# VectorE takes a tile's outputs one tile later, behind the low weights of the next tile but one

## The chip, the cores and the metric

One core of one Trainium2 chip runs the whole program. The metric is the device time of one launch in microseconds (us), as the median of several runs; the profile is of one execution, with its own time beside it.

## The reference, cut to what matters

The input x has 64 sequences of 128 tokens with 256 features. The reference applies two gated residual steps:

```python
x = x + tanh(g_xattn[0]) * cross_attention(layernorm(x), ctx)      # 16 heads of 16
probs = softmax((layernorm(x) @ Wg + bg) / 5.0)                    # 8 experts
vals, idx = top_k(probs, 2); gates = vals / (sum(vals) + 1e-9)     # 2 of 8 for each token
h = gelu(layernorm(x) @ W1[e] + b1[e])                             # 256 -> 512
y = sum over the two chosen e of gate[e] * (h @ W2[e] + b2[e])     # 512 -> 256
x = x + tanh(g_ffn[0]) * y
```

The reference computes every expert for every token; only the two chosen ones have a gate that is not zero.

## The kernel before, in words

The kernel has two phases. The first runs attention over 16 groups of four sequences and, two groups behind, the router. GpSimd scatters each normalised row, with its gates and its row number, into a table in device memory, sorted by expert. The second phase runs the chosen experts over that table in 71 tiles of 256 rows (TILES = 64 + 8 - 1). The router's counts fill 67 of them; the last four are dummies that run on a spare block of rows. Tiles 0 to 11 are written out (`last_group` hangs the router's work for the last group, and `late_table` the list of the later tiles, between their steps), tiles 12 to 65 are a loop of six (RING), tiles 66 to 70 are a tail.

Each engine runs its own instruction stream in program order, and they meet in semaphores. All products are made in three passes over a high and a low half, so each operand has a `_hi` and a `_lo` tile. For tile k of the second phase the streams are:

- TensorE (`tile`, L1416): `hidden(k+1)`, 24 matmuls into psX (L1325); `tile_transposed(k+2)` into psW (L1310); `expert_out(k)`, 24 matmuls into psP (L1339). `hidden` waits for the low half of the rows (xe_lo), and for both halves of the weights. `expert_out(k)` waits for h_lo of tile k, and for the outputs of tile k-2 to have left psP.
- ScalarE: `gelu_half(k,0)`, `tile_hi(k+1)` (xe_hi, L704), `gelu_half(k,1)`, `first_weights_hi(k+2)` (w1s_hi, L699). A gelu half is two activations, L715 and L716, for each of two column blocks.
- VectorE (`tile`, L1110): `first_weights(k+2)`, which loads the tile's expert number into a register (L1017), copies the bias column (b1s, L1019) and makes the low half of the weights (w1s_lo, L1021) once ScalarE has made the high half; `h_out(k+1,0)` (h_lo, L1028); `x_out(k+2)` (xe_lo, L1013); `h_out(k+1,1)`; and `y_out(k)`. The last one loads the expert number again (L1034), waits for `expert_out(k)` and for the adds of tile k-2 to have landed, adds the bias out of psP (y, L1038) and multiplies by the gate (L1042, two instructions).
- GpSimd (`add_tile`, L593): two indirect DMAs add tile k's 256 rows into the output (L605). They wait for `y_out(k)`, and where `tile_fence` says so (the expert changes, or the tile is a dummy) for the adds of tile k-1 to have landed.
- SyncE loads the rows of tile k+6 into the ring slot of tile k once tile k's adds have landed.

At the join of the phases (turn t == NG), the first tile's steps stand between the last steps of attention: `first_weights(0, 0)` and `x_out(0, 0)` in unit w = 6, `first_weights(1, 1)` in unit w = 7. TensorE runs `hidden(0)` in w = 7. Steps of VectorE in w = 6 ahead of those two are `residual`, `statistics2`, `turned` and `ranks_out` (L839 to L917).

Of the kernel before, what the change touches and what calls it, by code (L numbers as in the profile page):

```python
# [30 lines left out]
RING = 6  # L31
# [15 lines left out]
def gated_xattn_moe(nc, x, ctx_in, mask, g_xattn, g_ffn, Wq, bq, Wkv, bkv, Wp, bp, Wg, bg, W1, b1, W2, b2, out):  # L47
    NB, S, D = x.shape
    E, _, H = W1.shape
    NG = NB // G  # L50
# [3 lines left out]
    TILES = TOP * N // TR + E - 1  # L54
# [13 lines left out]
    with ExitStack() as stack:  # L68
# [258 lines left out]
        def proj_batch(t, w):  # L327
            n = G * (t - 1) + w // 2
            return n if w % 2 and 0 <= n < NB else None

        def residual_batch(t, w):

            return proj_batch(t, w - 1) if w > 0 else proj_batch(t - 1, UNITS - 1)
# [463 lines left out]
        def _(dve):  # L797
# [13 lines left out]
            def row_max(u):  # L811
                n, hf = u // 2, u % 2
                dve.wait_ge(s_rdy, u + 1)
                dve.tensor_reduce(nm[:, n % 2, 0:NH].rearrange("p (j i) -> p i j", i=STRIPS)[:, 2 * hf:2 * (hf + 1)], psS.rearrange("p i (j k) -> p i j k", k=P), AX_X, ALU.max,  # L814
                                  negate=True).then_inc(nm_rdy, 1)
# [8 lines left out]
            def normalize(n):  # L824

                dve.wait_ge(dve_step, steps[0])
                link(dve.tensor_tensor(o_t[:, :, :, 0:DH], o_t[:, :, :, 0:DH],
                                       rz[:].rearrange("p (j k) -> p j k", j=QUADS).unsqueeze(3).to_broadcast([P, QUADS, STRIPS, DH]), ALU.mult))
                if n >= 2:
                    dve.wait_ge(proj_rdy, n - 1)  # L830
                for c in range(KC):
                    ins = dve.transpose(aT[:, n % 2, c], o_t[:, 2 * c:2 * c + 2, :, 0:DH].rearrange("p h k d -> p k h d"))
                ins.then_inc(aT_rdy, 1)

            def residual(n):
                g, b = n // G, n % G
                dve.wait_ge(proj_rdy, n + 1)
                dve.wait_ge(xb_rdy, g + 1)
                dve.scalar_tensor_tensor(xr[:, g % 3, b], psA[:, 0:D], gate_tanh[:, 0:1], xr[:, g % 3, b], ALU.mult, ALU.add  # L839
                                         ).then_inc(x1_rdy, 1)  # L840

            def statistics2(n):
                g, b = n // G, n % G
                dve.wait_ge(x1_rdy, n + 1)
                mark(dve.bn_stats(stat2[:, b], xr[:, g % 3, b]))
# [162 lines left out]
            def x_out(i, k):  # L1008

                j = i * RING + k  # L1010
                hi = xe_hi[:, k % 2].rearrange("p c n -> p (c n)")
                dve.wait_ge(xh_rdy.handle, xh_rdy.at(j, 1))
                dve.tensor_tensor(xe_lo[:, k % 2].rearrange("p c n -> p (c n)"), psW[:, 0], hi, ALU.subtract).then_inc(xe_ev.handle, 1)  # L1013

            def first_weights(j, s):

                e = dve.value_load(tile_exp[0:1, bass.ds(j, 1)], min_val=0, max_val=E - 1)  # L1017
                dve.wait_ge(h_act.handle, h_act.at(j, -2))
                dve.tensor_copy(b1s[:, s], b1c[:, bass.ds(e, 1), :].rearrange("p e m -> p (e m)"))  # L1019
                dve.wait_ge(hi_copied.handle, hi_copied.at(j, 1))  # L1020
                dve.tensor_tensor(w1s_lo[:, s].rearrange("p c n -> p (c n)"), w1[:, bass.ds(e, 1)].rearrange("p e c n -> p (e c n)"),  # L1021
                                  w1s_hi[:, s].rearrange("p c n -> p (c n)"), ALU.subtract).then_inc(lo_copied.handle, 1)

            def h_out(i, k, q):

                j = i * RING + k
                dve.wait_ge(h_act.handle, h_act.at(j, q + 1))
                dve.tensor_tensor(h_lo[:, k % 2, 2 * q:2 * q + 2], hT[:, 2 * q:2 * q + 2], h_hi[:, k % 2, 2 * q:2 * q + 2],  # L1028
                                  ALU.subtract).then_inc(h_split.handle, 1)

            def y_out(i, k):

                j = i * RING + k
                e = dve.value_load(tile_exp[0:1, bass.ds(j, 1)], min_val=0, max_val=E - 1)  # L1034
                dve.wait_ge(y_rdy.handle, y_rdy.at(j, 1))
                if not isinstance(j, int) or j >= 2:
                    dve.wait_ge(added[k % 2].handle, added[k % 2].at(i, k // 2))
                dve.tensor_tensor(y[:, k % 2], psP[:, k % 2].rearrange("p (a n) -> p a n", a=T),  # L1038
                                  b2_row[:, bass.ds(e, 1)].to_broadcast([P, T, D]), ALU.add).then_inc(y_step.handle, 1)
                dve.wait_ge(y_step.handle, y_step.at(j, 1))  # L1040
                for a in range(T):
                    ins = dve.tensor_scalar(y[:, k % 2, a], y[:, k % 2, a], xt[:, k, a, bass.ds(e + D, 1)], None, ALU.mult)  # L1042
                ins.then_inc(y_ev.handle, 1)
# [8 lines left out]
            for t in TURNS:  # L1052
                ahead, after, tail = t + 1, t + 2, t - 2
                has_ahead, has_after, has_tail = 0 <= ahead < NG, 0 <= after < NG, 0 <= tail < NG
                if t == 0:
                    dve.wait_ge(bvp_rdy, 1)
                    dve.tensor_tensor(bp_row[:], bp_row[:], psA[:, 0:D], ALU.add).then_inc(bp_sum, 1)
                for w in range(UNITS):
                    if w % 2 == 0 and residual_batch(t, w) is not None:
                        residual(residual_batch(t, w))  # L1060
                        statistics2(residual_batch(t, w))
                    if proj_batch(t, w) is not None:
                        normalize(proj_batch(t, w))
                    if 0 <= t < NG:
                        row_max(UNITS * t + w)
                    if tok_batch(t, w) is not None:
                        turned(tok_batch(t, w))
                    if w == 0 and has_tail:
                        moments2(tail)
                    if w == 1 and has_tail:  # L1070
                        normal_x1(tail)
                    if w == 1 and 0 <= tail - 1 < NG:
                        destinations(tail - 1)
                    if w == 1 and tail == NG - KEPT:
                        kept_counts()
                    if w == 3 and t == NG:
                        early_table()
                    if w == 3 and has_tail:
                        logits_out(tail)
                    if w == 4 and has_after:  # L1080
                        statistics(after, range(G // 2))
                    if w == 5 and has_after:
                        statistics(after, range(G // 2, G))
                        moments(after)
                    if w == 5 and has_tail:
                        two_best(tail)
                        picked(tail)
                    if w == 6 and has_tail:
                        ranks_out(tail)
                    if w == 6 and t == NG:  # L1090
                        dve.wait_ge(w1_ld, 16 * E)
                        dve.wait_ge(bias_ld, 32 * E)
                        first_weights(0, 0)
                        x_out(0, 0)
                    if w == 7 and t == NG:
                        first_weights(1, 1)
                    if w == 7 and has_tail:
                        gates(tail)
# [10 lines left out]

            def tile(i, k, between=None):  # L1110
                first_weights(i * RING + k + 2, k % 2)
                h_out(i + (k + 1) // RING, (k + 1) % RING, 0)
                if between is not None:
                    between(0)
                x_out(i + (k + 2) // RING, (k + 2) % RING)
                h_out(i + (k + 1) // RING, (k + 1) % RING, 1)
                if between is not None:
                    between(1)
                y_out(i, k)

            LATE_AT = [(4, 1), (5, 0), (5, 1), (6, 0), (6, 1), (7, 0), (7, 1)]

# [25 lines left out]
            for k in range(TILES % RING):  # L1148
                if k + 2 < TILES % RING:
                    first_weights(TILES - TILES % RING + k + 2, k % 2)  # L1150
                if k + 1 < TILES % RING:
                    h_out(TILES // RING, k + 1, 0)
                if k + 2 < TILES % RING:
                    x_out(TILES // RING, k + 2)
                if k + 1 < TILES % RING:
                    h_out(TILES // RING, k + 1, 1)
                y_out(TILES // RING, k)

        @block.tensor
        def _(pe):  # L1160
# [317 lines left out]
```

## Time and profile before

| | us |
|---|---|
| median of 3 runs | 1074.06 |
| lowest and highest run | 1073.36, 1077.55 |
| the profiled execution | 1071.04 |
| its span, first to last instruction | 1069.3 |
| TensorE busy in it | 1005.8 (94%) |
| VectorE, ScalarE, GpSimd busy | 781.1, 624.7, 583.6 |

The span is what the trace shows; the execution's own time is 1.74 us longer, and the median is 3.02 us above that execution. Busy shares are means over two phases that have different limits. The expert phase begins at 599.7 us of the span.

### The profile page before, as it was taken

How to read it: one execution, taken by the hardware profiler on the slowest of the kernel's cores; microseconds unless marked ns; L12 is line 12 of the kernel's file. 1: busy time of each engine (PE TensorE's matmuls, PEld its weight loads, DVE VectorE, ACT ScalarE, POOL GpSimd, SP SyncE). 2: the span in 40 equal slices, each digit the busy share in tenths (PEclk: the TensorE clock that was granted, in tenths of full speed). 3: DMA queues.
4: the chain of work that ended last, by engine and by line, in shares of the span. 5: the costliest groups of instructions: out<-in, count | busy, mean ns of one | idle time of the engine just before them, and what ended most of it. 6: DMA issues, size and time to landing. Idle time of an engine off the chain costs nothing.

```text
span 1069.3 us, 32439 instructions
## 1 busy us (share of the span) xinstructions
PE 1005.8 (94%) x11469; PEld 853.0 (80%) x11470; DVE 781.1 (73%) x2000; ACT 624.7 (58%) x1190; POOL 583.6 (55%) x453
## 2 busy tenths in 40 slices
PE   2899999999999999999989797999999999999993
PEld 1567777777777777777767697999999999999993
DVE  0257778887789777887778777777777777777772
ACT  1355555545555455554544585677777777777771
POOL 7324456556565555445442357655666566566654
PEclk9999999999999999999988899999999999999997
DMA  5444455545564454535363347554554555554543
GB/s 124 120 117 100 101 167 170 141 112 162 159 171 101 118 147 140 147 85 139 101 186 123 121 76 190 95 88 83 97 84 81 97 85 85 92 86 83 99 72 40
DMA packets 115581, 122.56 MB, mean 115 GB/s; under 512 B 22416, under 2 KB 100880, under 8 KB 115472
## 3 DMA queue, kind: packets, MB, share of 16 engines
q1 hardware_dynamic: 84048, 83.82, 30.2%
q0 software_dynamic: 26592, 36.46, 19.2%
q8 instruction: 74, 1.21, 0.5%
q10 hardware_dynamic: 4832, 0.79, 0.4%
q14 instruction: 35, 0.29, 0.1%
HBM read 56.12 MB, written 47.60 MB: 97 GB/s over the span
## 4 chain that ended last, share of the span: by engine, by line
PE 81%; DVE 7%; DMA 4%; issue 3%; SPq 2%; ACTq 1%; POOL 1%; DVEq 1%; ACT 0%; POOLq 0%
PE psX L1325 16%; PE psP L1339 16%; PE psX L1183 11%; PE psW L1270 5%; PE psP L1206 5%; PE psW L1263 5%; PE psP L1227 5%; PE psW L1279 5%; DMA out<-y,xt 3%; PE psW L1288 3%; PE psW L1310 2%; SPq L397 2%; PE psP L1219 2%; PE psW L1249 2%; PE psX L1190 2%
## 5 line engine op out<-in xcount | busy, mean ns | idle before, releaser
L605 POOL DMA_INDIRECT out<-y,xt x142 | 265.6, 1870 | 170.0 <-DMA out<-y,xt 131.5
L644 ACT ACTIVATE pT<-psX 128x1024 f32<-128x1024 f32 x128 | 130.9, 1023 | 142.1 <-PE psX L1190 142.1
L814 DVE TENSOR_REDUCE nm<-psX 128x8 f32<-128x1024 f32 x128 | 156.5, 1222 | 55.9 <-PE psX L1183 53.0
L715 ACT ACTIVATE hT<-psX,b1s 128x256 f32<-128x256 f32 x284 | 135.4, 477 | 104.6 <-PE psX L1325 104.5
L1325 PE MATMUL psX<-xe_hi,w1s_hi 128*128 128x256 f32 x568 | 162.6, 286 | 12.5 <-DVE xe_lo L1013 10.1
L1339 PE MATMUL psP<-w_hi,h_hi 128*128 x568 | 164.4, 289 | 0.0
L1325 PE MATMUL psX<-xe_hi,w1s_lo 128*128 128x256 f32 x568 | 162.0, 285 | 0.0
L1325 PE MATMUL psX<-xe_lo,w1s_hi 128*128 128x256 f32 x568 | 162.0, 285 | 0.0
L560 POOL DMA_INDIRECT routed_rows<-rows,dest_no x128 | 126.9, 991 | 64.2 <-issue 34.6
L1339 PE MATMUL psP<-w_lo,h_hi 128*128 x568 | 158.9, 280 | 0.0
L1339 PE MATMUL psP<-w_hi,h_lo 128*128 x568 | 158.5, 279 | 0.0
L1183 PEld LDWEIGHTS psX<-k_a,q_a 17*128 17x128 f32 x2048 | 125.3, 187 | 40.0 <-issue 31.4
L1183 PE MATMUL psX<-k_a,q_a 17*128 17x128 f32 x2048 | 150.0, 285 | 5.0 <-DVE nm L814 2.1
L1190 PE MATMUL psX<-q_a,k_a 18*128 18x128 f32 x2048 | 150.1, 285 | 0.1
L716 ACT ACTIVATE h_hi<-psX,b1s 128x256 fp32r<-128x256 f32 x284 | 136.6, 481 | 0.0
L535 POOL TENSOR_SCALAR var_eps<-mv 128x4 f32<-128x4 f32 x32 | 8.5, 267 | 220.3 <-DVE mv L850 116.7
L1190 PEld LDWEIGHTS psX<-q_a,k_a 18*128 18x128 f32 x2048 | 125.3, 187 | 1.6 <-ACT pT L644 0.9
L1028 DVE TENSOR_TENSOR h_lo<-hT,h_hi 128x512 fp32r<-128x512 f32 x142 | 97.7, 688 | 35.7 <-ACT h_hi L716 35.2
L1325 PEld LDWEIGHTS psX<-xe_hi,w1s_hi 128*128 128x128 f32 x568 | 109.9, 193 | 13.8 <-DVE xe_lo L1013 11.1
L1325 PEld LDWEIGHTS psX<-xe_lo,w1s_hi 128*128 128x128 f32 x568 | 110.1, 194 | 0.0
L1325 PEld LDWEIGHTS psX<-xe_hi,w1s_lo 128*128 128x128 f32 x568 | 109.9, 194 | 0.0
L1339 PEld LDWEIGHTS psP<-w_lo,h_hi 128*128 128x128 f32 x568 | 106.9, 188 | 0.0
(181 smaller groups left out, 2112.6 us busy)
## 6 DMA issues: line engine op xcount, KB each, us to landing
xt<-routed_rows SPq DMA_DIRECT2D x71, 272.0 KB, 2.9
cg<-in_ctx SPq DMA_DIRECT2D x16, 512.0 KB
xg<-in_x SPq DMA_DIRECT2D x16, 512.0 KB
k_a<-k_d SPq DMA_DIRECT2D x128, 64.0 KB, 2.4
q_a<-q_d SPq DMA_DIRECT2D x128, 64.0 KB, 2.5
xr<-in_x SPq DMA_DIRECT2D x16, 512.0 KB
out<-xr SPq DMA_DIRECT2D x16, 512.0 KB
q_a<-m_sb SPq DMA_DIRECT2D x256, 2.0 KB
```

Source lines behind the costliest of these rows:

```text
L560: pool.indirect_dma_start(x_rows, bass.IndirectOffsetOnAxis(ap=dest_no[:, g % 2, k, b:b + 1], axis=0), rows[:, g % 2, b, :], None).then_in ...
L605: pool.indirect_dma_start(out, bass.IndirectOffsetOnAxis(ap=xt[:, k, a_, ID:ID + 1].bitcast(U32), axis=0), y[:, k % 2, a_, :], None, compu ...
L644: act.activation(pT[:, s % 3].rearrange("p i j k -> p (i j k)"), psT.rearrange("p i n -> p (i n)"), ACT.Exp).then_inc(p_rdy, 1)
L715: act.activation(hT[:, m], h, ACT.Gelu, bias=b1s[:, k % 2, m:m + 1])
L716: ins = act.activation(h_hi[:, k % 2, m], h, ACT.Gelu, bias=b1s[:, k % 2, m:m + 1])
L814: dve.tensor_reduce(nm[:, n % 2, 0:NH].rearrange("p (j i) -> p i j", i=STRIPS)[:, 2 * hf:2 * (hf + 1)], psS.rearrange("p i (j k) -> p i j ...
L1028: dve.tensor_tensor(h_lo[:, k % 2, 2 * q:2 * q + 2], hT[:, 2 * q:2 * q + 2], h_hi[:, k % 2, 2 * q:2 * q + 2], ALU.subtract).then_inc(h_spl ...
L1183: ins = pe.matmul(psS[:, i, j * P:(j + 1) * P], q_a[row:row + DH + 1, g % 2, j, at], k_a[row:row + DH + 1, g % 2, j, at], start=True, stop ...
L1190: ins = pe.matmul(psT[:, i, j * P:(j + 1) * P], k_a[row:row + DH + 2, gs % 2, j, at], q_a[row:row + DH + 2, gs % 2, j, at], start=True, st ...
L1206: ins = pe.matmul(psO[ROWS * i:ROWS * i + DH + 1, j * P:(j + 1) * P], v_a[:, g % 2, b, QUADS * i + j], pT[:, (2 * n + i // 2) % 3, i % 2, ...
L1325: ins = pe.matmul(bank[2 * s + q][:, (m % 2) * TR:(m % 2 + 1) * TR], w[:, s, c, m * P:(m + 1) * P], xs[:, s, c], start=(c == 0 and n == 0) ...
L1339: ins = pe.matmul(psP[:, k % 2, a * D:(a + 1) * D], hs[:, k % 2, m, a * P:(a + 1) * P], w[:, bass.ds(e, 1), m].rearrange("p e n -> p (e n) ...
```

## The change

VectorE's step `y_out` leaves the end of tile k's block. It now stands in the next tile's block, behind `first_weights` of the tile two ahead. In the join, `first_weights(0, 0)` moves from unit w = 6 to w = 5. The other engines' streams are as they were.

```diff
                     if w == 6 and has_tail:
                         ranks_out(tail)
-                    if w == 6 and t == NG:
+                    if w == 5 and t == NG:
                         dve.wait_ge(w1_ld, 16 * E)
                         dve.wait_ge(bias_ld, 32 * E)
                         first_weights(0, 0)
+                    if w == 6 and t == NG:
                         x_out(0, 0)
                     if w == 7 and t == NG:
                         first_weights(1, 1)
...
             def tile(i, k, between=None):
                 first_weights(i * RING + k + 2, k % 2)
+                if not isinstance(i, int) or i * RING + k > 0:
+                    y_out(i + (k - 1) // RING, (k - 1) % RING)
                 h_out(i + (k + 1) // RING, (k + 1) % RING, 0)
                 if between is not None:
                     between(0)
...
                 h_out(i + (k + 1) // RING, (k + 1) % RING, 1)
                 if between is not None:
                     between(1)
-                y_out(i, k)
...
             for k in range(TILES % RING):
                 if k + 2 < TILES % RING:
                     first_weights(TILES - TILES % RING + k + 2, k % 2)
+                y_out(TILES // RING + (k - 1) // RING, (k - 1) % RING)
                 if k + 1 < TILES % RING:
                     h_out(TILES // RING, k + 1, 0)
...
                     h_out(TILES // RING, k + 1, 1)
-                y_out(TILES // RING, k)
+            y_out(TILES // RING, TILES % RING - 1)
```

## Rows read from the trace of the kernel before

**Rows 1.** The page's part 4: shares of the chain that ended last.
```profile
PE 81%; DVE 7%; DMA 4%; issue 3%; SPq 2%; ACTq 1%; POOL 1%; DVEq 1%; ACT 0%; POOLq 0%
```

**Rows 2.** Windows: stretch, PE, PEld, DVE, ACT, POOL busy, PE clock, DMA share, GB/s.
```profile
640.00:680.00 40.00, 33.65 (x266) 32.83 (x265) 31.53 (x73) 23.28 (x52) 28.39 (x19) 0.96 0.64 153
680.00:1000.00 320.00, 320.00 (x2713) 320.00 (x2712) 240.98 (x418) 238.74 (x523) 196.03 (x105) 1.00 0.53 88
```

**Rows 3.** Waits, 590 to 680 us: total us, times, longest.
```profile
PE psX L1325 <- DVE xe_lo L1013: 10.1, 5, 3.7
```

**Rows 4.** Timeline, TensorE: start, duration, operation, [idle before, releaser].
```profile
599.72 0.44 PE L1325 MATMUL psX<-xe_hi,w1s_hi 128*128 128x256 f32 x1 [3.71 <-DVE xe_lo L1013]
...
608.10 0.35 PE L1325 MATMUL psX<-xe_hi,w1s_hi 128*128 128x256 f32 x1 [2.45 <-ACT h_hi L716]
...
667.97 0.43 PE L1325 MATMUL psX<-xe_hi,w1s_hi 128*128 128x256 f32 x1 [2.19 <-DVE xe_lo L1013]
```

**Rows 5.** Chain that ended last, 660 to 690 us: start, duration, what.
```profile
667.97 4.63 PE psX L1325 x24
...
675.87 2.87 PE psX L1325 x24
```

**Rows 6.** Windows, one microsecond within the first of these two.
```profile
669.00:670.00 1.00, 1.00 (x7) 1.00 (x6) 0.33 (x3) 0.00 (x0) 0.83 (x1) 0.50 0.62 47
```

**Rows 7.** Timeline, VectorE, the join of the phases.
```profile
594.02 0.19 DVE L898 TENSOR_TENSOR pick<-one 128x32 bf16<-128x32 f32 x1
594.65 0.48 DVE L839 SCALAR_TENSOR_TENSOR xr<-psP,gate_tanh,xr 128x256 f32<-128x256 f32 x1 [0.44 <-PE psP L1227]
...
596.59 0.16 DVE L917 TENSOR_TENSOR base<-base,psW 128x8 f32<-128x8 f32 x1
597.69 0.17 DVE L1019 COPY b1s<-b1c 128x4 f32 x1 [0.94 <-issue]
...
598.98 0.68 DVE L1013 TENSOR_TENSOR xe_lo<-psW,xe_hi 128x512 fp32r<-128x512 f32 x1
```

**Rows 8.** Timeline, VectorE, the tiles that carry the last group's work.
```profile
640.41 0.17 DVE L1019 COPY b1s<-b1c 128x4 f32 x1 [0.28 <-issue]
...
647.63 0.17 DVE L1019 COPY b1s<-b1c 128x4 f32 x1 [0.28 <-issue]
...
655.49 0.17 DVE L1019 COPY b1s<-b1c 128x4 f32 x1 [0.22 <-issue]
...
661.81 0.69 DVE L1038 TENSOR_TENSOR y<-psP,b_row 128x512 f32<-128x512 f32 x1 [1.05 <-issue]
...
664.13 0.17 DVE L1019 COPY b1s<-b1c 128x4 f32 x1 [0.64 <-issue]
```

**Rows 9.** Timeline, one tile of the steady loop, all engines.
```profile
904.17 0.62 DVE L1042 TENSOR_SCALAR y<-y,xt 128x256 f32<-128x256 f32 x2
...
905.67 1.56 POOL L605 DMA_INDIRECT out<-y,xt  x1 [1.87 <-DMA out<-y,xt]
...
907.46 0.68 DVE L1013 TENSOR_TENSOR xe_lo<-psW,xe_hi 128x512 fp32r<-128x512 f32 x1
...
908.32 1.08 ACT L699 ACTIVATE w1s_hi<-w 128x1024 fp32r x1
...
909.03 0.28 PE L1325 MATMUL psX<-xe_hi,w1s_hi 128*128 128x256 f32 x1
...
909.42 0.69 DVE L1038 TENSOR_TENSOR y<-psP,b_row 128x512 f32<-128x512 f32 x1 [0.24 <-PE psP L1339]
```

**Rows 10.** Timeline of the end, VectorE and GpSimd; the last line from the chain.
```profile
1028.30 1.22 DVE L1021 TENSOR_TENSOR w1s_lo<-w,w1s_hi 128x1024 fp32r<-128x1024 f32 x1
...
1028.60 2.35 POOL L605 DMA_INDIRECT out<-y,xt  x1 [1.99 <-DMA out<-y,xt]
...
1063.94 1.56 POOL L605 DMA_INDIRECT out<-y,xt  x1 [0.30 <-issue]
...
1031.26 3.80 DMA out<-y,xt
```

## The prediction

> **What bounds the kernel now.** I read the chain of waits first. TensorE holds 81% of it, VectorE 7%, DMA 4% [rows 1]. Next come the windows, because a mean over two phases says little: from 680 to 1000 us TensorE is busy without a gap, and VectorE only 241 of 320 us, while from 640 to 680 us TensorE has 6.35 us of idle time and VectorE 31.5 us of work in 40 [rows 2]. So the steady loop belongs to TensorE; what VectorE can give back lies outside it. The waits say where: between 590 and 680 us the first layer waited five times, 10.1 us in all, for xe_lo, the low half of the rows, which VectorE makes [rows 3]. One of the five is the very first, 3.71 us [rows 4], so four others share 6.4 us. They lie in the tiles in which VectorE also does the router's work for the last group and the list of the later tiles. A sixth stall, 2.45 us before the second tile, hangs on work that follows the first tile's matmuls [rows 4]. Last I read the end. TensorE's work is over well before the span ends, and the chain there runs over GpSimd's adds: the add issued at 1028.60 us started as soon as VectorE's outputs were there, and behind it come dummies that wait for one another's landing, down to the last issue at 1063.94 [rows 10].
>
> **Steady loop, 54 tiles and the tail: nothing on TensorE.** Put the start of a tile's first-layer matmuls at 0 (909.03). ScalarE's high weights for two tiles on are ready at 908.32 + 1.08 = 909.40, so at 0.37; y_out starts now at 0.39 [rows 9]. In the changed stream the subtraction for the low weights stands first and can begin only at about 0.4 to 0.5. It takes 1.22 us [rows 10], and y_out follows it. A row may start a little before the one ahead has ended, so I take 1.15 us by which y starts later than before. After that the stream holds the same work as before up to xe_lo: the two steps are only exchanged. Now xe_lo ends at 908.14, 0.89 us before TensorE needs it [rows 9]. I expect it a little sooner, because the time that the sequencer spends on the register load falls into a wait. The 0.89 us covers this edit; if the cover went, each of 57 tiles would pay the excess. The low weights themselves come earlier. Behind the delayed y_out are queued GpSimd's adds, and behind them the loads of the ring six tiles on and the outputs two tiles on. An add begins 0.88 us after the gate multiplication ends (904.79 to 905.67) and y has two tiles, 12.3 us, before its buffer is wanted, so 1.15 us is hidden there. Bounds for this part: 0 and, if half the cover of 0.89 us were overrun after all, +0.5 us for each of a few tiles with an expert change, say +3; I take 0, since the row nearest to it shows TensorE with no gap at all.
>
> **The join: -0.5 us.** Now VectorE ends the picks at 594.02, idles 0.44 us for TensorE, does the steps of w = 6 up to 596.59, then loads the register, copies the bias (597.69), subtracts the weights and reaches x_out at 598.98 [rows 7]. From 596.59 to 597.69 are 1.10 us, and 1.29 from there to x_out. With the weights moved ahead, the bias copy starts at 594.02 + 1.10 = 595.12, the next step at 596.41. That is 1.76 later than 594.65, so the last step of w = 6 starts at 598.35, and x_out 0.16 later, at 598.51. It gains 0.47: the former idle time and a little overlap, not the 2.3 us of the moved step, as VectorE is full here. Ends: 0 if the load can't overlap, 2.3 if the delayed residual cost nothing and all of it ran under other work; the rows are near to 0.5. TensorE's first layer starts that much sooner, and what follows hangs on it.
>
> **Tiles with the last group's work: -1.4 us.** Here VectorE never waits for data, so the exchange of two steps saves only what it hides. Two register loads are exposed in each tile. The one ahead of y stands behind a step whose end is awaited: 1.05 us of issue time. The one ahead of the bias copy follows the gate multiplication and shows 0.28, 0.28, 0.22 and 0.64 us in the four tiles before the four stalls [rows 8]. In the changed stream the load for the weights inherits the exposed place, and the load for y is issued under the 1.22 us subtraction, which covers 1.05. So each tile loses its second gap: 0.28 + 0.28 + 0.22 + 0.64 = 1.42 us. The bounds are 0, if loads do not overlap with a running instruction, and 4 x 1.05 = 4.2, if both loads found cover. I take 1.4. TensorE's four stalls shrink from 6.4 to about 5.0; y_out itself stays in the way of xe_lo, as every tile has its y ahead of its x_out in both orders. What is late next is xe_lo again.
>
> **The clock.** After the 2.19 us stall at 667.97 the 24 matmuls take 4.63 us, those of a later tile 2.87 [rows 5], and in the stretch from 669 the granted clock reads 0.50 [rows 6], which is the 1.2 GHz level and not 2.4. The 2.45 us stall at 608.10 [rows 4] was followed by short durations. So a stall of that size may or may not bring the clock down. The price is 4.63 - 2.87 = 1.76 us, and a stall 0.3 to 0.6 us shorter may avoid it. I leave it out of the sum (between 0 and -1.76) and make it a rival.
>
> **The end: +0.4 us.** Tile 65's outputs are 1.15 us later against TensorE. Now its first add starts at 1028.60, 0.30 us into the 1.22 us subtraction on VectorE, and takes 2.35 us, where another takes 1.56 [rows 9, 10]. In the changed stream that subtraction is over before y, so the add should take 1.56: 0.79 back. 1.15 - 0.79 = 0.36. From there 3.80 us pass from issue to landing [rows 10], and the dummies follow at their own pace, whatever TensorE gained before 65. Bounds: -0.8 to +1.5.
> The Trainium skill, GPSIMD Engine Reference, section 8 "Key points", says that GpSimd shares its SBUF interfaces with VectorE and contends with VectorE instructions that have two SBUF inputs. The row of 2.35 us agrees. By that rule the subtraction for h_lo, with two SBUF inputs as well, would hold an add too, and in the new order the adds start near it; the sum at the end would then be up to +1.15 instead of +0.4.
>
> **The sum.** 0 - 0.5 - 1.4 + 0.4 = -1.5 us on the profiled execution, 1071.04 to 1069.5. The median of the runs lies 3.02 us above that execution, so 1074.06 - 1.5 = 1072.6.
>
> **Rivals.**
> (a) The clock stays up at 668, or the exposed loads find more cover: a further -1.76, so 1070.8. For it: shorter stalls. Against it: 2.0 us or so of idle time remains in the tile before. If the loads also reached their bound, 1.76 + 2.8 more go, 1068; a time beyond 0.5% below (5.4 us, about what a measurement of this kernel can tell from no change) needs even more, such as nearly all of the 6.4 + 3.7 us of stalls.
> (b) Slower: the subtraction becomes a wait for ScalarE with y behind it. It is issued at the moment when the high weights are ready (0.37 against 0.39). In the loop nothing on VectorE can pass it. Where ScalarE is late, y, h_lo and xe_lo are all late. It decides from the point where the weights come more than 0.89 us later than now; at 0.1 us over that in 57 tiles it is +5.7 - 1.5, so 1078.3; in a few tiles only, 1075.5. Against it: ScalarE is idle for 81 us of the 320 [rows 2].
> (c) The change gives nothing on the path: the adds at the end bound the time by another way, or y's delay of 1.15 us stays whole and the loads do not overlap: 0 - 0.5 + 1.15, so 1074.7.
>
> **Chances.** Forecast (1072.6, from 1071.7 to 1073.7): 0.47. (a) 0.28, of which 0.08 lies beyond 0.5%. (b) 0.09, of which 0.05 lies beyond. (c) 0.16. Faster by over 0.5% thus 0.08, slower 0.05, within 0.87. The range takes in (a) and (c) and the scatter of the runs, whose three values reach from 1073.36 to 1077.55: 1068.5 to 1076.5.
>
> **What would show it.** The step of the join: x_out's first row about 0.5 us sooner, the 3.71 us stall near 3.2. The tiles behind: the bias copy carries the long issue gap, y none, and four stalls sum to about 5.0. The loop: TensorE still without a gap, y about 1.15 us later behind the tile's start, first adds of 1.56 us in place of 2.4. The clock: 4.63 us once more for the tile after the last stall, or 2.87. The end: the last add some 1.5 us sooner. Wrong would make it a gap in TensorE's loop, a stall there on xe_lo, a new wait of outputs for landings, or loads that cost the same wherever they stand.

## The result and the profile after

| | before | changed |
|---|---|---|
| median of 20 runs each | 1072.03 us | 1066.13 us |
| lowest and highest run | 1066.64, 1078.70 | 1060.61, 1072.30 |
| the profiled execution | 1071.04 us | 1069.40 us |
| its span | 1069.3 us | 1067.7 us |

The ratio is 0.9948, 95% interval 0.9926 to 0.9971: 3 to 8 us faster. Single executions differ by more than that in the attention phase: tile 0's first layer begins at 599.7 us in the profile before and at 602.8 after, and between 594 and 607 in those of the experiments. TensorE's granted clock goes with it: over the first 590 us it is 0.98 in the profile with the start at 594 (`y_late`) and 0.96 in the one with 607 (`before_fill`). The runs show the same. Of the twenty of the changed kernel, the four fastest (1060.6 to 1061.7 us) have a mean clock of 0.984 to 0.986, the eight above 1069 us one of 0.970 to 0.975. So from here on the traces are compared over the interval from that row, tile 0's first row of `hidden`, to the end of the span. It is 1069.3 - 599.72 = 469.6 us before and 1067.7 - 602.82 = 464.9 us after. The stall ahead of it is told beside it.

Windows of the changed kernel, columns as in [rows 2]:

```profile
640.00:680.00 40.00, 35.47 (x294) 34.65 (x293) 33.70 (x76) 26.30 (x59) 28.03 (x19) 1.00 0.67 156
680.00:1000.00 320.00, 320.00 (x2712) 320.00 (x2711) 243.37 (x418) 238.54 (x521) 172.39 (x105) 1.00 0.53 88
```

The steady loop is as full as in [rows 2], and GpSimd has 24 us less to do in it (172.39 against 196.03). TensorE's idle time from 640 to 680 us fell from 6.35 to 4.53 us, and the granted clock of that stretch rose from 0.96 to 1.00. Waits of the changed kernel, 590 to 680 us, against [rows 3]:

```profile
PE psX L1328 <- DVE xe_lo L1013: 7.5, 5, 3.0
```

TensorE's timeline in the changed kernel, against [rows 4] (the line 1325 of before is 1328 here):

```profile
602.82 0.39 PE L1328 MATMUL psX<-xe_hi,w1s_hi 128*128 128x256 f32 x1 [2.98 <-DVE xe_lo L1013]
...
660.06 0.39 PE L1328 MATMUL psX<-xe_hi,w1s_hi 128*128 128x256 f32 x1 [1.71 <-DVE xe_lo L1013]
...
667.77 0.39 PE L1328 MATMUL psX<-xe_hi,w1s_hi 128*128 128x256 f32 x1 [1.31 <-DVE xe_lo L1013]
```

and its chain, against [rows 5]:

```profile
602.82 3.14 PE psX L1328 x24
...
667.77 3.12 PE psX L1328 x24
```

All five stalls on xe_lo are shorter. And the 24 matmuls of tile 9, 4.63 us before, take 3.12. So do those of tile 0, where the profile before has 4.63 us too. Its chain, and one microsecond of its windows with the granted clock (third number from the end) at 0.50, which is the 1.2 GHz level and not 2.4:

```profile
599.72 4.63 PE psX L1325 x24
```

```profile
600.00:601.00 1.00, 1.00 (x6) 1.00 (x6) 0.72 (x4) 0.00 (x0) 0.00 (x0) 0.50 0.08 16
```

A tile whose 24 first-layer matmuls take 4.2 to 4.6 us, and not 3.1, is called slow from here on. The interval holds both slow tiles. They are worth 3.0 us, more than the 1.8 us that the four stalls in it give. The join, VectorE, against [rows 7]:

```profile
598.79 0.17 DVE L1019 COPY b1s<-b1c 128x4 f32 x1 [0.91 <-issue]
...
600.08 0.48 DVE L839 SCALAR_TENSOR_TENSOR xr<-psP,gate_tanh,xr 128x256 f32<-128x256 f32 x1
602.00 0.16 DVE L917 TENSOR_TENSOR base<-base,psW 128x8 f32<-128x8 f32 x1
602.08 0.69 DVE L1013 TENSOR_TENSOR xe_lo<-psW,xe_hi 128x512 fp32r<-128x512 f32 x1
```

The low weights come first, L839 has no idle time ahead of it any more, and xe_lo follows L917 at once. Two of the tiles with the last group's work, against [rows 8]:

```profile
654.81 0.17 DVE L1019 COPY b1s<-b1c 128x4 f32 x1 [1.12 <-issue]
654.96 1.23 DVE L1021 TENSOR_TENSOR w1s_lo<-w,w1s_hi 128x1024 fp32r<-128x1024 f32 x1
656.10 0.68 DVE L1038 TENSOR_TENSOR y<-psP,b_row 128x512 f32<-128x512 f32 x1
...
662.19 0.17 DVE L1019 COPY b1s<-b1c 128x4 f32 x1 [0.78 <-DVE t_row L1002]
...
664.38 0.62 DVE L1042 TENSOR_SCALAR y<-y,xt 128x256 f32<-128x256 f32 x2
```

The long gap stands before the bias copy now and none before y. One tile of the steady loop, against [rows 9]:

```profile
826.79 1.09 ACT L699 ACTIVATE w1s_hi<-w 128x1024 fp32r x1
...
828.14 1.22 DVE L1021 TENSOR_TENSOR w1s_lo<-w,w1s_hi 128x1024 fp32r<-128x1024 f32 x1
829.28 0.68 DVE L1038 TENSOR_TENSOR y<-psP,b_row 128x512 f32<-128x512 f32 x1
...
831.62 1.56 POOL L605 DMA_INDIRECT out<-y,xt  x1 [2.53 <-DMA out<-y,xt]
```

Behind the start of a tile's first layer, y begins 1.87 us later in the mean of tiles 12 to 65, where it was 0.47 before; xe_lo begins at 4.18, where it was 4.45.

### The profile page after: what moved, and what is told of

The parts are those of the page before. It is cut to its first block, busy times and chain, and to the rows that moved or that the text cites. A ratio compares the mean times of both kernels' runs of the same rounds, so it can differ in the third digit from the quotient of the medians.

```text
span 1067.7 us, 32466 instructions
## 1 busy us (share of the span) xinstructions
PE 1007.9 (94%) x11469; PEld 853.4 (80%) x11470; DVE 782.2 (73%) x2000; ACT 624.8 (59%) x1190; POOL 553.5 (52%) x453
## 4 chain that ended last, share of the span: by engine, by line
PE 78%; DVE 8%; DMA 5%; issue 3%; SPq 2%; POOL 1%; ACTq 1%; DVEq 1%; POOLq 0%; ACT 0%
PE psX L1328 15%; PE psP L1342 15%; PE psX L1186 10%; PE psW L1273 6%; PE psW L1266 5%; PE psP L1209 5%; PE psP L1230 5%; PE psW L1282 5%; DMA out<-y,xt 4%; PE psW L1291 3%; PE psW L1313 2%; SPq L397 2%; PE psW L1259 2%; PE psX L1193 2%; PE psP L1222 2%
## 5 line engine op out<-in xcount | busy, mean ns | idle before, releaser
L605 POOL DMA_INDIRECT out<-y,xt x142 | 233.9, 1647 | 197.2 <-DMA out<-y,xt 142.1
```

The costliest lines, as they stand in the source:

```text
L605: pool.indirect_dma_start(out, bass.IndirectOffsetOnAxis(ap=xt[:, k, a_, ID:ID + 1].bitcast(U32), axis=0), y[:, k % 2, a_, :], None, compu ...
```

## The experiments

The question: the forecast gave 1.5 us, the change 5.6 by the runs (ratio times 1072.03) and 5.4 by the traces (0.7 at the stall before tile 0, 4.7 in the interval). Theory: the surplus is TensorE's clock, which no longer falls behind the shorter stalls. Rival: VectorE's new order itself frees more than the register loads.

### The kernel before once more

> The kernel before once more, unchanged, as a second look. From the first row of tile 0's first layer to the end of the span the first profile has 469.6 us: four stalls on xe_lo before tiles 6 to 9 (1.34, 0.81, 2.02, 2.19 us) and 24 matmuls of 4.63 us at tile 0 and at tile 9, 3.1 elsewhere. Clock theory (the change's surplus over the forecast is the clock staying up after shorter stalls): the stalls repeat to 0.1 us, and tiles 0 and 9 mostly take 4.6 us again. Rival (the clock falls by chance, whatever the stall): the slow tiles move to other places or vanish. Time ratio 1.00 either way.

Measured: ratio 0.9999 (0.9973 to 1.0026), interval 469.8 us; stalls of 3.72, 1.34, 0.94, 2.11 and 2.01 us. Its chain at tile 9, again at the lower clock:

```profile
671.13 4.63 PE psX L1325 x24
```

What follows: both slow tiles, 0 and 9, came again, so they are not an accident of one execution.

### The join alone

```diff
-                    if w == 6 and t == NG:
+                    if w == 5 and t == NG:
...
                         first_weights(0, 0)
+                    if w == 6 and t == NG:
                         x_out(0, 0)
```

> Only the first tile's low weights go to the earlier unit; y_out stays where it was. Sum theory: the stall before tile 0 goes from 3.71 to about 3.0 to 3.2 us, the four later stalls keep 6.4 us; ratio 0.9993. Clock theory adds 1.5 us if tile 0 then takes 3.1 us in place of 4.63, and keeps tile 9 at 4.63: from tile 0 to the end 468.1 us, ratio 0.998.

Measured: ratio 0.9978 (0.9953 to 1.0002), interval 467.1 us, tile 0 at 3.14 us behind a stall of 3.00. The four later stalls are 1.35, 0.92, 1.98 and 0.61: here tile 8 ran at the lower clock (4.26 us) in place of tile 9. Its timeline before tile 9:

```profile
673.02 0.38 PE L1326 MATMUL psX<-xe_hi,w1s_hi 128*128 128x256 f32 x1 [0.61 <-DVE xe_lo L1013]
```

What follows: 2.5 us less in the interval from an edit that only shortens a stall ahead of it by 0.7. About 1.5 of it is tile 0's clock. The rest, about 1, is in the other pair: TensorE's slower tile 8 leaves VectorE time to catch up, and the stall behind it shrinks from 2.1 to 0.6. So a slow tile costs its full 1.5 us only where no stall on VectorE follows it.

### y_out alone

The whole diff but for the join.

> Only y_out moves; the first tile's low weights stay in the later unit. Clock theory: stall before tile 0 is 3.7 us and tile 0 takes 4.6; the four stalls sum to 4.5 us and tile 9 takes 3.1: from tile 0 to the end 466.4 us, ratio 0.997. If the order of y alone explains all, the interval is 464.9 with tile 0 at 3.1, ratio 0.995.

Measured: interval 467.7 us; ratio 0.9992 (0.9960 to 1.0023), which does not tell 0.997 from 1. Stalls 0.97, 0.23, 2.14 and 1.30 us, 4.6 in sum; tile 9 fast; tile 0 slow behind 3.70, and here tile 1 too:

```profile
595.57 4.52 PE psX L1327 x24
```

What follows: the four stalls shrink by y's move alone, by 1.7 us (6.36 to 4.64), and with the join left as it was tile 0 stays slow. I had not expected tile 1 at 4.46 us; it costs 1.3 us, and the interval is 1.3 us above the 466.4 that I expected.

### The order of before with the stalls filled

```diff
+                if isinstance(j, int) and j in FILL:
+                    pe.wait_ge(h_act.handle, h_act.at(j, -3))
+                    for _ in range(FILL[j]):
+                        pe.matmul(bank[2 * (k % 2)], w2_hi[:, 0, 0, 0:P], w2_hi[:, 0, 0:2].rearrange("p c n -> p (c n)"), start=True, stop=True)
                 pe.wait_ge(xe_ev.handle, xe_ev.at(j, 1))
```

`FILL` gives the number of filler matmuls before each tile's first layer. They keep TensorE busy and their results are not used.

> The order of before, with TensorE kept busy in the stalls: matmuls of 512 columns into a free PSUM bank ahead of the waits, 13 before tile 0, 4, 2, 7 and 8 before tiles 6 to 9 (some 0.22 us each), all meant to end before the wait does. Clock theory: the first-layer matmuls start when they did, to 0.2 us, but tiles 0 and 9 take 3.1 us each, so the interval from tile 0 to the end is 466.5 us and the ratio 0.997. Rival (the gain is in VectorE's order, not in the clock): nothing is gained, 469.6, ratio 1.000 or a little above.

> The order of before with filler matmuls in all six stalls, tile 1's too: 16, 10, 5, 3, 8, 8 of them before tiles 0, 1, 6, 7, 8, 9. With tile 1 left bare the clock fell there instead of at tile 0 (its 24 matmuls took 4.61 us). Clock theory: now every first layer takes 3.0 to 3.15 us and the interval from tile 0 to the end is 469.7 - 1.5 - 1.5 = 466.7 us, while VectorE's order is that of before. Rival (the clock falls by chance, filled or not): one or two tiles still take 4.5.

Measured: the first has ratio 0.9969 (0.9941 to 0.9998) and an interval of 468.6 us. Of the five filled stalls 0.3 to 0.7 us stay idle. Tiles 0 and 9 take 3.13 and 3.14 us, but tile 1, whose stall of 2.5 us was not filled, takes 4.6:

```profile
614.29 4.60 PE psX L1330 x24
```

The second, with that one filled too, has no slow tile at all, and 467.3 us (expected 466.7); its ratio is 0.9995 (0.9964 to 1.0025). What follows: with VectorE's order of before, keeping TensorE busy removes the slow tiles and 2.3 us of the interval, so that part of the gain is the clock and not the order. This rests on the trace alone: the ratio's interval holds both 0.998 and 1.000.

### y_out moved in tiles 0 to 11 only, and from tile 12 on only

```diff
 # y_early
             for j in range(NE):
-                tile(j // RING, j % RING, last_group(j))
+                tile_new(j // RING, j % RING, last_group(j))
+            y_out(1, RING - 1)
```

`tile_new` is the changed kernel's `tile`, beside the one of before.

> y_out is taken one tile later in tiles 0 to 11 only; loop and tail keep the order of before, and the join too. Theory (all of the gain lies in tiles 6 to 9): four stalls sum to 4.5 to 4.7 us against 6.4, the loop's 53 tiles take 325.42 us, the tail 16.7; from tile 0 to the end 467.9 us less 1.5 if tile 9 stays fast, so as y_only (467.7). Rival (the loop's order helps too): 1 us or more worse than y_only.

> y_out is taken one tile later only from tile 12 on; tiles 0 to 11 and the join are those of before. Theory: nothing is gained before tile 12 (stalls 6.4 us, tiles 0 and 9 at 4.6 us), the loop takes 325.42 us as in both kernels, the tail 16.6 to 16.9, although GpSimd's first adds take 1.56 us in place of 2.4: from tile 0 to the end 469.7 us, ratio 1.000. Rival (the shorter adds pay at the end): up to 1 us less.

Measured for y_early: stalls 0.96, 0.30, 1.91, 1.30 (4.5 us), tile 9 fast, interval 466.6 us, ratio 0.9981 (0.9949 to 1.0013). For y_late: ratio 0.9985 (0.9957 to 1.0014), interval 467.4 us. The kernel of `y_late` was built from the changed one and, unlike the expectation above says, had the join's move in it, so it is to be read against the join alone, 467.1: stall 3.00, tile 0 at 3.13, then 1.34, 1.06, 2.03 and 0.63 with tile 8 at 4.25, the same picture row by row. From tile 12 to tile 65 every profile of every kernel here takes 325.42 us (one 325.41), and from TensorE's last matmul to the end 15.4 to 17.0 us, with no order by kernel: 16.5 and 16.7 before, 16.6 and 16.8 in the changed one. What follows: all of the gain that the traces show lies before tile 12; neither the loop nor the shorter adds give anything.

### Only the register load moved

```diff
                 first_weights(i * RING + k + 2, k % 2)
+                e = y_expert(i * RING + k)
...
-                y_out(i, k)
+                y_out(i, k, e)
```

> The order of before, but the register load for y stands behind the low-weight subtraction in every tile, so it is issued under 1.2 us of work. Theory of the loads (in tiles 6 to 9 VectorE never waits for data, and a load costs about 1.05 us where it follows a step whose end is awaited): the gaps ahead of y, 0.63, 1.09, 1.10 and 1.05 us, go to 0.1, and the four stalls fall from 6.4 to about 2.6 us; with tile 9 off the slow clock the interval from tile 0 to the end is 464.5 us, more than the change brings in this part. Rival (loads do not overlap with a running instruction, the swap saves something else): stalls stay at 6.4 us, 469.7.

Measured: ratio 0.9949 (0.9916 to 0.9981), not to be told from the whole change's 0.9948. Interval 465.8 us, with tiles 0 and 1 slow (4.57 and 4.44 us) as the join was not moved. The four stalls are 0.70, 0.60, 1.25 and 1.05, in sum 3.6. VectorE's timeline ahead of tile 7:

```profile
643.80 0.69 DVE L1041 TENSOR_TENSOR y<-psP,b_row 128x512 f32<-128x512 f32 x1
...
646.29 0.19 DVE L1019 COPY b1s<-b1c 128x4 f32 x1 [0.98 <-ACT h_hi L716]
```

What follows: the gaps ahead of y are gone, so loads do overlap with a running instruction. Of the 3.8 us expected, 2.8 came. In three of the four tiles the bias copy now waits for ScalarE's gelu, 0.98, 0.43 and 0.41 us.

### The changed kernel again, and three that go further

`join_hoist` is the kernel of the last section with the join's move. `after_hoist` is the changed kernel with this:

```diff
                 x_out(i + (k + 2) // RING, (k + 2) % RING)
+                if isinstance(i, int) and i * RING + k + 3 < NE:
+                    n = i * RING + k + 3
+                    loaded[n] = dve.value_load(tile_exp[0:1, bass.ds(n, 1)], min_val=0, max_val=E - 1)
```

`after_hoist_fill` adds the filler matmuls to it.

> The changed kernel once more. Clock theory by the profiles so far: every execution with a 3.7 us stall before tile 0 had that tile at 4.4 to 4.6 us, every one with 3.0 had it at 3.1; every one with some 2 us before tile 8 and again before tile 9 had a slow tile among these two, none with 1.3 before tile 9 had. So again: stalls 3.0 and 2.5, then 4.5 us in four, all first layers 3.0 to 3.15, interval from tile 0 to the end 464.9 (+/-0.7, from the last adds' landings); ratio 0.995. Rival (the first profile was lucky): a tile of 4.3 to 4.6 us.

> The join's move together with the order of before and y's register load behind the subtraction: what the change does at the join, and in place of moving y only its load. Stalls: 3.0 before tile 0 and tile 0 at 3.1 us, tile 1 at 3.1 too (4.44 where the join was not moved), four stalls of 3.6 us. From tile 0 to the end 465.8 - 1.4 - 1.4 = 463.0 us, ratio 0.993. Rival (the join's gain comes only with y's move): 465.8.

> The changed kernel, and for tiles 3 to 11 the register load for the weights is issued one tile ahead, behind x_out. Theory of the loads: the gap ahead of the bias copy, about 1.05 us behind an awaited step, goes to 0.1 to 0.4; the four stalls fall from 4.5 to about 2 us; from tile 0 to the end 462.5 us, ratio 0.9925. Rival (as in the run before, VectorE then waits for ScalarE's high half of h instead): stalls of 3 us or more, 463.5.

> The run before, with filler matmuls in the stalls: 12, 10, 2 and 2 before tiles 0, 1, 6 and 8. Clock theory: where the profile shows no slow tile any more, filling the stalls gives nothing: as the run before, to 0.3 us, in the interval from tile 0 to the end. Rival: if the clock still falls in some executions, the median of the runs is a little lower with the fillers than without.

| | ratio (95% interval) | interval, us | stalls before tiles 0; 6, 7, 8, 9 | slow tiles |
|---|---|---|---|---|
| after_again | 0.9962 (0.9930 to 0.9994) | 466.4 | 3.17; 0.98, 0.29, 1.87, 0 | 0, 8 |
| join_hoist | 0.9942 (0.9906 to 0.9979) | 463.4 | 2.97; 0.70, 0.48, 1.36, 1.05 | none |
| after_hoist | 0.9929 (0.9893 to 0.9964) | 462.6 | 2.99; 0.33, 0, 1.12, 0.83 | none |
| after_hoist_fill | 0.9921 (0.9890 to 0.9951) | 462.1 | 0; 0, 0, 0.80, 0.65 | none |

The second profile of the changed kernel is not what I expected. Tiles 0 and 8 are slow:

```profile
600.42 4.63 PE psX L1328 x24
...
659.02 4.63 PE psX L1328 x24
```

So a stall of 3.17 us was followed by a slow tile 0, and 1.87 by a slow tile 8. The latter cost almost nothing, since the 1.3 us stall before tile 9 went with it. So the interval still fell by 3.3 us, though two tiles were slow as in the kernel before.

What follows for the rest: the loads' theory held (462.6 us where 462.5 was expected). Of the four stalls those of 0.3, 1.1 and 0.8 us remain. With the load alone moved the interval is 463.4 us, and with y moved 464.9, both with the join's move and no slow tile. The fastest kernel is the last, with a median of 1061.88 us beside 1070.68 for the kernel before on the same chip. The fillers in it give nothing that can be told from none: of the 0.5 us between the last two intervals 0.3 lie behind TensorE's last matmul, and the two ratios overlap.

### Does the length of the stall before tile 0 decide?

`fill_short` puts three filler matmuls at the start of the stall in the kernel before. `x_long` makes tile 0's xe_lo twice over in the changed one:

```diff
+                if isinstance(j, int) and j == 0:
+                    link(dve.tensor_tensor(xe_lo[:, k % 2].rearrange("p c n -> p (c n)"), psW[:, 0], hi, ALU.subtract))
```

> The kernel before with only three filler matmuls of 512 columns right at the start of the stall before tile 0: its idle part goes from 3.7 to about 3.05 us, as in the changed kernel, and xe_lo comes when it did. Theory (the length of the stall decides): tile 0 takes 3.1 us and not 4.6; tile 9 stays slow at 4.6; interval from tile 0 to the end 468.1 us. Rival (chance, or where the join stands in time): tile 0 at 4.6 as in all five profiles with the long stall, 469.7.

> The changed kernel with the subtraction for tile 0's xe_lo done twice over, each awaited, some 0.7 us more: the stall before tile 0 goes from 3.0 to 3.7 us. Theory (the time at which the first layer begins after the last matmuls decides, filled for 0.65 us or not): tile 0 takes 4.5 us, tile 1 maybe too; tiles 8 and 9 stay fast; interval from tile 0 to the end 466.4 us or more. Rival (chance): 3.1 us as in five of six profiles with the join moved, 464.9.

Measured in two profiles each, without a series of runs: `fill_short` has 3.01 and 3.02 us of idle time and tile 0 at 4.56 and 4.55 (tile 1 at 4.4 in both, tile 9 at 4.6); intervals of 469.6 and 470.9. `x_long` has 4.04 and 4.02 us, 1.0 more than the changed kernel and not 0.7 as meant, and tile 0 at 4.63 in both; 466.5 and 466.4. TensorE's timeline and the chain of the first `fill_short`:

```profile
595.58 0.39 PE L1330 MATMUL psX<-xe_hi,w1s_hi 128*128 128x256 f32 x1 [3.01 <-DVE xe_lo L1014]
```

```profile
595.58 4.56 PE psX L1330 x24
```

and the chain of the first `x_long`:

```profile
601.95 4.63 PE psX L1330 x24
```

What follows: idle time of 3.0 us alone is no rule. Filled at its start, it was followed by the slow tile in both profiles. Where the first layer itself starts 0.7 us sooner, tile 0 was fast in five of six profiles (slow in `after_again`). Where it starts 3.7 us or more behind the work ahead of it and that time is not filled to near its end, it was slow in nine of nine.

The granted clock orders these fifteen profiles without an exception. In every one it had been low once already, in attention's last units, and had risen again before tile 0. Windows of the changed kernel, and of the kernel before, around that rise:

```profile
597.40:597.90 0.50, 0.50 (x3) 0.41 (x2) 0.45 (x4) 0.00 (x0) 0.00 (x0) 0.50 0.76 161
598.00:598.50 0.50, 0.50 (x3) 0.44 (x3) 0.00 (x0) 0.00 (x0) 0.00 (x0) 1.00 0.79 270
```

```profile
592.50:593.00 0.50, 0.50 (x16) 0.40 (x12) 0.47 (x8) 0.50 (x1) 0.00 (x0) 0.50 0.91 246
593.20:593.70 0.50, 0.50 (x17) 0.29 (x6) 0.43 (x5) 0.00 (x0) 0.00 (x0) 1.00 0.61 161
```

The rise came 4.9 to 5.0 us ahead of tile 0's first row in the five profiles in which tile 0 was fast, and 5.5 to 6.6 us ahead in the ten in which it was slow, with 6.05 in `after_again`. Among these ten, tile 1 was slow too in the five with 5.5 to 5.7 us and fast in the five with 6.05 to 6.6. So which tile is slow goes with where the last low stretch ended, and that differs between executions of one kernel. This order was found afterwards; no run was made to test it.

## Why the prediction was wrong, point by point

The forecast was 1072.6 us, from 1068.5 to 1076.5, and the median came at 1066.13. Of the 6.5 us between them, 2.0 lie in the base: the three runs that I started from had a median of 1074.06, twenty have 1072.03. The other 4.4 are the gain, 5.9 us by the two medians and not 1.5.

**The clock** is the step that failed. I left it out of the sum, at one price of 1.76 us for tile 9. It has two places, and each is worth 1.5 us: I took the price against a tile of 2.87 us in a stream without gaps, but a tile behind a stall takes 3.1 us at the higher clock. The kernel before has tile 0 at 4.63 us in both profiles, and the interval's first matmul in [rows 4] hints at it, with 0.44 us, as the one at 667.97 has, where that at 608.10 has 0.35. (A single row is no proof: in `fill_short` it reads 0.39 and the tile is slow. The group in the chain is.) I read the clock at tile 9 only, so the step at the join missed its larger part. Measured: 1.5 us at tile 0, gone in one of the two profiles of the changed kernel and in five of the six with the join moved and that stall neither filled nor lengthened; and 1.5 us at tile 9. One of tiles 8 and 9 was slow in all six profiles that have the old order there (two of the kernel before, join_only, y_late, fill_short twice) and in one of six with the new order (two of the changed kernel, y_only, y_early, x_long twice). In slow tiles the two profiles of the changed kernel are 3.0 and 0.0 us better than the kernel before. The second gains in its stalls instead: they sum to 3.1 us, as slow tile 8 leaves none before tile 9.

**The join**, -0.5 us: the mechanism was right. The stall went from 3.71 to 2.98, -0.7, and to 3.17 in the second profile.

**Tiles with the last group's work**, -1.4 us: right in kind, short by 0.4. The four stalls went from 6.36 to 4.52 us, -1.8 (-1.7 and -1.9 with y's move alone in `y_only` and `y_early`). The load for y costs nothing now, and the one for the weights has inherited the gap, 1.12 us. The missing 0.4 shows in the last of these tiles: the gate multiplication at 664.38 takes 0.62 us where it took 0.84 at 662.65 before, and the inherited gap is 0.78 where y's was 1.05 [rows 8].

**The steady loop**, 0 us: right, to 0.01 us. y starts 1.4 us later and not 1.15, and xe_lo 0.27 sooner.

**The end**, +0.4 us: too high. Tile 65's first add takes 1.56 us as forecast, but the time from TensorE's last matmul to the end is 16.6 and 16.8 us against 16.5 and 16.7, so the term is +0.1. Over all profiles this time scatters by more, from 15.4 to 17.0.

The second add of a tile has taken over part of what the first one lost. Tile 65's first add, at 1028.00 in the changed kernel, falls between two subtractions for h_lo and takes 1.56 us. Its second, at 1029.86, starts 0.28 us into the one at 1029.58 and takes 1.84. In the mean of the loop the first adds went from 2.12 to 1.56 us and the second ones from 1.65 to 1.74. The Trainium skill's GPSIMD Engine Reference, section 8 "Key points", says that GpSimd contends with VectorE instructions that have two SBUF inputs; these rows agree, for the adds under the 1.22 us subtraction before and for the one under h_lo now. The +1.15 at the end that the prediction drew from this rule did not come. The first add is free of it, and what the second lost, tile 66's two adds gave back: they take 1.56 us each, where they took 2.08 and 1.95.

**Rivals.** (a), the clock stays up, was the nearest, and 1070.8 still too high, as it had one place of two. (b), a wait for ScalarE's high weights in front of y, shows in no row of the loop: the low weights begin 0.35 us behind the end of the high ones in the mean. What VectorE does wait for longer, 40.9 us between 680 and 1000 us where it was 24.6, is ScalarE's gelu ahead of h_lo, and TensorE's loop has no gap from it. (c) fell with the tail's +0.1.

With the sizes of these runs in place of mine the sum is, against the kernel before: -0.7 (join) and -4.7 (interval) in the first profile, -0.5 and -3.3 in the second; the mean of the two is -4.6 us. The runs say -5.6 (3.1 to 7.9) and, twelve more of them on another occasion, -4.1 (0.6 to 7.5).

Still open: what makes the clock fall behind a stall in one execution and not in another of the same kernel (tile 0 of the changed kernel), and why tile 1 is slow in six of the eight profiles in which tile 0's low weights were left in the later unit and no filler stood before tile 1. The traces show how often, and that it goes with the end of the last low stretch; they do not show the rule. Nor do the runs say which of the two profiles of the changed kernel is the typical one, as their 3.1 to 7.9 us takes in both sums, 5.4 and 3.8.

## What to carry to other kernels

A stall of the matmul engine can have a second price, the matmuls behind it at the lower clock, here 1.5 us a time behind stalls of 1.9 to 4 us; in the first profile of the changed kernel the two slow tiles that went were worth 3.0 us and the trimmed stalls 2.6. Look at the duration of the whole group behind every stall, and put it in the sum with a chance. Before moving a step on a full engine, look at what its register loads wait for: moving the load alone gave as much as moving the step. And where a phase of the kernel scatters by 10 us from run to run, compare traces from a fixed row on, and take more than one profile of each kernel: the second of the changed one told another story than the first.

## What the runs showed of the hardware

- VectorE's load of a register from SBUF leaves 0.6 to 1.1 us of idle time where nothing covers it (0.91 at the join, 0.56 to 1.13 in the four tiles of the changed kernel), and none that the profile shows behind a subtraction of 1.22 us that is still running.
- A GpSimd indirect DMA takes 1.56 us, 2.35 when it starts 0.3 us into that subtraction, and 1.84 when it starts 0.28 us into one of 0.69 us. Taking this away in the loop's tiles saved 24 us of GpSimd's time and nothing of the kernel's.
- A slow tile in front of a stall on VectorE is nearly free: with tile 8 at 4.63 us the stall of 1.3 us before tile 9 is gone.
- Attention's start of the expert phase moved between 594 and 607 us over 18 profiles of nearly the same program, with no order by kernel but with TensorE's granted clock in attention, 0.98 at one end and 0.96 at the other.
- The clock fell behind idle times as short as 1.87 us, and stayed up behind one of 2.46 us in the same profile (tiles 8 and 1 of `after_again`).
